# Forty-eight extra matmuls as TensorE's first work in three stages of a graph network kernel

## The edit

A helper issues 48 matmuls of bf16, each with 128 x 128 weights and 256 columns, into columns of PSUM that the stage does not use at that time. The attention sum calls it after the wait for VectorE's first clears, the count stage and the tanh stage before anything else on TensorE. In the count stage the columns are slots that are used later, so VectorE waits for the last of the 48 before it clears the slots.

```diff
+WARM_UP = 48
...
+def warm_up(pe, k, bank):
+
+
+    for t in range(WARM_UP):
+        mm = pe.matmul(bank, k.ident_h[:], over_blocks(k.ident_h[:], [P, 2, P]), start=(t == 0), stop=(t == WARM_UP - 1))
+    return mm
...
-    onehots, staged, accumulated, freed, kept, cleared = (k.sem("ct_" + s) for s in (
-        "onehots", "staged", "accumulated", "freed", "kept", "cleared"))
+    onehots, staged, accumulated, freed, kept, cleared, warmed = (k.sem("ct_" + s) for s in (
+        "onehots", "staged", "accumulated", "freed", "kept", "cleared", "warmed"))
...
                 dve.memset(zeros[:], 0.0).then_inc(cleared, 1)
+                dve.wait_ge(warmed, 1)
                 dve.memset(slots[:], 0.0).then_inc(freed, 16)
...
                 bounded = [pe.alloc_register(f"bounded{n}") for n in range(Q)]
+                warm_up(pe, k, slots[:, 0:256]).then_inc(warmed, 1)
                 with pe.Fori(0, SEG_LOOPS) as i:
...
                 pe.wait_ge(cleared, 1)
+                warm_up(pe, k, found[:, 1, 256:512])
...
             def _(pe):
+                warm_up(pe, k, query[:, 3, 256:512])
+
                 def body(i):
```

## The program it belongs to

```python
# layer 0: attention over the edges that end in a node
scores_mean = (concat([x[dst], edge]) @ attn_W + attn_b).mean(axis=1)
exp_scores = exp(scores_mean - segment_max(scores_mean, dst)[dst])
weights = exp_scores / (segment_sum(exp_scores, dst)[dst] + EPS)
messages = segment_sum((edge @ ev_W + ev_b) * weights[:, None], dst)     # "attention sum"
...
# layers 1 and 3 sum rows of nodes over all edges; the kernel multiplies by a
# 3125 x 3125 matrix that holds how often each (src, dst) pair occurs       # "count stage"
agg = segment_sum((Xn @ msg_w + msg_b)[dst], src)
...
# layer 1: attention with a tanh over the edges, by source
e = tanh((Xn @ Wq)[src] + (Xn @ Wk)[dst])                                 # "tanh stage"
scores = e @ Wphi
...
```

## Baseline

| | us |
|---|---|
| median of three runs | 6726.95 |
| the profiled execution's own time | 6727.17 |
| its span in the trace | 6725.4 |

### One profiled run, no edit

The page is one execution under the profiler, slowest core; times in us unless marked ns, Lnnn a source line. Parts: engine busy times, 40 slices in busy tenths (PEclk is TensorE's granted clock), DMA queues, the critical chain, the costliest instruction groups (busy, mean ns, idle before and its releaser), DMA issues. The chain is left out here.

```text
span 6725.4 us, 113157 instructions
## 1 busy us (share of the span) xinstructions
PE 4346.2 (65%) x28208; PEld 3516.6 (52%) x28209; DVE 3510.2 (52%) x9502; ACT 1663.7 (25%) x5202; POOL 3251.4 (48%) x3237
## 2 busy tenths in 40 slices
PE   4333331885888756655754444469669999986776
PEld 3222221764887344443444444457558888873333
DVE  6333332998777588874233333357654444442223
ACT  2000000222444035660011111169523333320000
POOL 2777776885750670000077777710047777750000
PEclk9999998996555655557855555579889999997888
DMA  6112112221221024542454545588323333345554
GB/s 200 53 52 53 53 52 63 73 73 38 52 51 44 9 71 123 149 144 111 149 156 156 158 158 156 158 183 244 91 60 77 76 77 77 76 55 191 201 191 160
DMA packets 767620, 725.23 MB, mean 108 GB/s; under 512 B 325458, under 2 KB 674382, under 8 KB 754718
## 3 DMA queue, kind: packets, MB, share of 16 engines
q1 hardware_dynamic: 650910, 560.35, 27.3%
q0 software_dynamic: 116608, 163.72, 10.2%
HBM read 498.13 MB, written 225.57 MB: 108 GB/s over the span
## 5 line engine op out<-in xcount | busy, mean ns | idle before, releaser
L1303 POOL DMA_INDIRECT th_rows<-table_kv,th_far x832 | 787.1, 946 | 1083.2 <-ACT th_far L1297 833.5
L1303 POOL DMA_INDIRECT ms_rows<-table_a,ms_far x832 | 815.4, 980 | 771.8 <-ACT ms_far L1297 552.4
L274 POOL DMA_INDIRECT ids_by_src<-src_meta,at x782 | 896.7, 1147 | 332.5 <-issue 243.0
L274 POOL DMA_INDIRECT rows_by_dst<-rk_rows,at x782 | 749.2, 958 | 348.3 <-issue 237.8
L1382 PE MATMUL th_query<-wide,th_oht 128*128 x1664 | 408.5, 427 | 513.7 <-DVE th_oht L1396 513.6
L1382 PEld LDWEIGHTS th_query<-wide,th_oht 128*128 128x128 f32 x1664 | 370.8, 328 | 563.2 <-issue 563.2
L859 PE MATMUL ct_slots<-ct_src_hot,ct_dst_hot 128*128 128x128 bf16 x1408 | 366.6, 285 | 278.7 <-issue 149.3
L1406 DVE TENSOR_TENSOR th_sum<-th_query,th_rows 128x256 f32<-128x256 f32 x208 | 88.3, 424 | 692.2 <-DMA th_rows<-table_kv,th_far 518.7
L1146 PE MATMUL as_sums<-as_wrows,as_oh 128*128 128x66 f32 x1664 | 401.6, 423 | 72.9 <-DVE sum L1140 72.3
L583 DVE TENSOR_TENSOR rk_m<-rk_eq,before 128x1024 bf16<-128x1024 f32 x100 | 122.4, 1224 | 618.6 <-PE rk_eq L450 618.6
L450 PE MATMUL rk_eq<-rk_oht 32*128 32x128 f32 x1600 | 123.7, 456 | 479.8 <-ACT rk_oht L488 479.8
(11 more groups left out here) (454 smaller groups left out, 10342.4 us busy)
## 6 DMA issues: line engine op xcount, KB each, us to landing
sg_gs_rows<-count_src SPq DMA_DIRECT2D x75, 1600.0 KB, 6.2
edges_by_src<-th_rows SPq DMA_DIRECT2D x208, 384.0 KB, 2.5
ws_rows<-edges_by_src SPq DMA_DIRECT2D x208, 384.0 KB, 4.1
count_src<-ct_out SPq DMA_DIRECT2D x625, 64.0 KB
gs_rows<-count_dst SPq DMA_DIRECT2D x25, 1600.0 KB, 6.3
count_dst<-ct_out SPq DMA_DIRECT2D x312, 128.0 KB
rows_by_dst<-blank_row SPq DMA_DIRECT2D x1, 27456.0 KB
sc_rows<-rows_by_dst SPq DMA_DIRECT2D x208, 132.0 KB, 2.1
```

What stands on the lines that cost most here:

```text
L274: pool.indirect_dma_start(table, bass.IndirectOffsetOnAxis(ap=at[0:lanes, place:place + 1], axis=0), rows[0:lanes], None).then_inc(sent, 16)
L1303: pool.indirect_dma_start(rows[:, s, g, 0:table.shape[1]], None, table, bass.IndirectOffsetOnAxis(ap=far[:, s, g:g + 1], axis=0)).then_inc ...
```

## On the chip

The kernel needs nearly the same time, 0.17% more.

The changed kernel takes 6738.97 us (median of 16 runs, 6729.39 to 6743.11) against 6726.65 us (16 runs, 6720.1 to 6735.04): a ratio of 1.0017, 95% interval 1.0009 to 1.0025. It is slower, by 12.3 us. The profiled execution has a span of 6737.0 us, 11.6 more than before.

The account below looks back on a forecast made before the run. The prediction took VectorE's waits for low-clock TensorE as the attention sum's recoverable time and GpSimd's gathers as the tanh stage's pace. It summed 6727 - 60 + 6 + 4 = 6677 us, range 6645 to 6745.

Parts of the forecast that it names:

- the strongest way to the other side: Attention sum: the clock falls at a short idle time and stays down, bursts are pure cost, about 6739 us.
- That the bursts raise the clock: All three stages: 48 matmuls lift TensorE's clock from 0.50 partway through a burst of 6 to 9 us.
- That the attention sum then keeps it: Attention sum: TensorE, busy about two thirds at the high clock, holds it as an earlier stage did.
- 60 us for the high clock: Attention sum: gain taken from VectorE's 73.0 us of waits for TensorE's lookups, at most all of them.
- The cost in the attention sum, +6: Attention sum: the burst stands ahead of the first lookup and costs 6 us.
- The cost in the count stage, +4: Count stage: the clear of the slots waits for the burst, which starts about a microsecond ahead; 4 us.
- No gain in the count stage: Count stage: the clock will be down again before the counting begins, so nothing is gained.
- Nothing in the tanh stage: Tanh stage: GpSimd's gathers set the pace, cost about 0; TensorE idles over 2 us per step, no gain.

## Review

### Why the prediction was wrong

It gave 6677 us and a 52% chance of a gain; measured were 6738.97 us against 6726.65 us before. That is inside its range of 6645 to 6745 us and 0.17% slower, in the band of 0.2% to which it gave 27%. It named a clock that falls again and bursts of pure cost as the strongest way to the other side, at 6739 us. The fit of that number is partly luck: its own terms, 6 and 4 us, end at 6737, and the idle times that it blamed were not what let the clock down in full work.

- **That the bursts raise the clock: right.** In the attention sum it went from 0.50 to 1.00 about 3 us into the burst, in the count stage and the tanh stage after 3.7 and 3.8 us.
- **That the attention sum then keeps it: wrong, and this is the step that failed.** It was argued from busy time: an earlier stage held 1.00 with TensorE busy 40.5 of 50 us, and this one was thought to be about two thirds busy, which is less than that stage's share and so no ground for the step even as it stood. In the changed kernel the clock was down 3 us after the burst, in the second of 208 steps, and stayed at 0.50; VectorE's waits for the lookups were 73.1 us instead of 73.0. The thin first steps alone do not explain it: with the burst after eight steps, the pipeline full, the clock fell 6.4 us after it, while TensorE was recorded as busy 2.97 of 3.00 us (1641 to 1644) and had not been idle for more than 0.39 us. The kernel took 6732.6 us. **The main cause is that the stage's own matmuls do not hold the high clock, so the bursts are work for nothing on the path.** Extra matmuls all through the stage did hold it: 6684.1 us, 44 us less than before the change. Extra matmuls at the turns of the loop alone did not (6729.2 us), nor did those in the steps alone, where it fell in an idle time of 1.81 us at a turn (6858.7 us). What in the full steps lets it fall, with hardly any idle time on record, stays open.
- **60 us for the high clock: mis-sized.** With the clock held by extra matmuls, some 48 us came back after the stage's start. The prediction let most of VectorE's 73 us of waits for the lookups go and took them for the most there was to gain; it counted VectorE as otherwise nearly always at work, where it was busy 57.6 of 75 us. Both miss where the gain lies. Of the 73.0 us, 58.1 were 50 waits at turns of the loop, and those stayed (55.4 us of waits remained). The 85 short ones, 15.0 us, went nearly all, and VectorE's instructions followed each other more closely, so that a step took about 2.02 us instead of 2.25.
- **The cost in the attention sum, +6: right.** The stage is 5.3 us longer. The burst took 6.8 us, inside the 6 to 9 forecast.
- **The cost in the count stage, +4: too small.** The stage is 5.9 us longer. Its own terms, a burst of 6 to 9 us that starts a microsecond ahead of the clear of the slots, make 5 to 8 us and not 4. Measured: the burst took 7.07 us; it began 1.47 us ahead of the time at which that clear would have come (1.34 us after the start of the small clear ahead of it, as before the change), so the head start was right; and the clear began 1.00 us after the burst's end, which was left out. That makes 6.6 us, by which the first product came later.
- **No gain in the count stage: right, and for two reasons.** The clock fell at 2323.4, 3.5 us after the burst, and the first product came at 2326.4. (In the earlier stage where the prediction read 1.9 us from TensorE's last matmul to the fall, the trace gives 1.7, from 1555.9 to 1557.6.) But even with the burst moved to just ahead of the counting, the clock fell in the fourth step, and the kernel took 6733.1 us.
- **Nothing in the tanh stage: right.** It lasted 1060.2 us against 1060.7; GpSimd's gathers go on during the burst. The clock stayed up for the first steps and fell at 3391.8, in an idle time.

That the outcome is the bursts' length in two stages is borne out by bursts of 96: 6751.1 us, about as much again (12.1 us after 12.3). The Trainium skill, "TensorE: Matmul & The Clock Gate", section "Back-to-back issue gap", gives the gap of an isolated matmul of N columns as N/1.2 ns when cold (the low clock) and N/2.4 + 2.5 ns when warm (the high one), from which an estimate for 256 columns is 213 and 109 ns. The trace agrees: in the attention sum's burst the starts lie 0.213 us apart at the low clock and 0.109 us at the high one, and the second 48 matmuls lengthened it from 6.83 to 12.04 us.

### What to carry to other kernels

A burst ahead of a loop buys the high clock only for as long as the loop itself would keep it, so look at the rows right after a burst, or put one into the middle of the loop for one run; if the clock falls within a few steps, the burst is pure cost. Count what waits for a burst: here it was paid nearly in full where an engine waited for it, and free where another engine set the pace. Filling the idle times as well can hold the clock, but here it took both kinds of gap: with the turns left open the kernel took 131 us more, since its extra work then ran at the low clock, and with the steps left open it gained nothing.

### What the runs showed that was not expected

- The record of busy time does not tell whether the clock will hold. With matmuls at the turns only, the clock fell at 1644.1 in a microsecond that was recorded as fully busy, and another stage kept 1.00 with 40.5 of 50 us. The Trainium skill, "TensorE: Matmul & The Clock Gate", section "A second HAM failure mode: psum-queue depth-cycling", tells of a kernel whose short pauses between groups of matmuls made the clock go up and down. The run with matmuls at the turns only agrees as far as that: up at 1668.0, down at 1671.4, with 0.40 us of idle time at most between its groups in between. Whether such pauses are what lets it fall, no run here shows.
- Nor does it tell which level the clock is at: it stood at 0.50 with TensorE busy 64.8 of 75 us, and 73.75 of 75 us with the turns filled, and at 1.00 in the earlier stage with 40.5 of 50. Matmuls take longer at the low clock (those of the sums 423 ns on average before, 279 ns with the clock held), which by itself raises the share.
- The burst did not raise the clock after a fixed time. Over all bursts of 48 it took from 2.6 to 5.7 us from the first of them, and they lasted from 6.7 to 8.2 us accordingly.
- The granted clock that a profile shows for the start of an execution can be wrong: from 350 to 400 us the kernel before shows 1.00 and the changed one 0.50, at the same speed. These are the stretches, first before, then after:

```profile
350.00:400.00 50.00, 18.98 (x150) 14.18 (x150) 16.23 (x31) 2.69 (x10) 37.96 (x40) 1.00 0.20 53
```

```profile
350.00:400.00 50.00, 18.96 (x150) 14.17 (x150) 16.24 (x31) 2.69 (x10) 38.09 (x40) 0.50 0.20 53
```

  TensorE did the same 150 matmuls in the same 19.0 us, so one of the two readings is wrong; they differ in this way up to about 1130 us. This also is why the mean clock of the profiled execution fell from 0.775 to 0.7 with the change, which says nothing of the time.
